# Scan stage: new PSUM places for delta and the transposes, and a later start for the weight casts

**Trace summary.** One profiled execution on the slowest core, in us unless ns is written; L12 is line 12 of the kernel. 1 busy time (PEld: TensorE's weight loads), 2 busy tenths in 40 slices (PEclk: granted clock), 3 DMA queues, 4 the chain that ended last, 5 costly groups with the idle time before them and its releaser, 6 DMA issues.

```text
span 3581.2 us, 40417 instructions; the slowest of 8 cores (3561.4 to 3581.2 us)
## 1 busy us (share of the span) xinstructions
PE 3035.1 (85%) x14026; PEld 1471.8 (41%) x14224; DVE 1345.9 (38%) x1833; ACT 1148.9 (32%) x1519; POOL 987.1 (28%) x707
## 2 busy tenths in 40 slices
PE   1668889888786799999998968774878999999899
PEld 0223333333372345555543423221833555555444
DVE  1556777777742221111111225666433111111122
ACT  1357777777531122222221112220321122222211
POOL 1245555555406421111106500000021011111073
PEclk8779998999858999999998989887589999999999
DMA  9279984773276479999975220000211788898663
GB/s 146 105 116 157 152 127 74 109 107 58 41 143 189 140 252 312 312 315 316 315 242 187 71 95 0 1 1 1 72 71 45 246 320 309 322 309 315 234 197 107
DMA packets 113859, 593.47 MB, mean 166 GB/s; under 512 B 10459, under 2 KB 34331, under 8 KB 92155
## 3 DMA queue, kind: packets, MB, share of 16 engines
q0 software_dynamic: 37040, 406.15, 42.9%
q1 hardware_dynamic: 52990, 172.61, 15.8%
q10 hardware_dynamic: 23632, 12.12, 1.5%
HBM read 557.95 MB, written 162.19 MB: 201 GB/s over the span
## 4 chain that ended last, share of the span: by engine, by line
PE 77%; DVE 9%; issue 3%; DMA 3%; ACT 3%; POOL 2%; another core or an unknown queue 2%; SPq 0%; DVEq 0%; ACTq 0%; POOLq 0%
PE psum L602 12%; PE psum L983 11%; PE psum L1165 9%; PE psum L1149 9%; PE psum L1137 9%; PE psum L999 6%; PE psum L1372 5%; PE psum L832 2%; PE psum L1167 2%; PE psum L1151 2%; PE psum L571 2%; PE psum L841 1%; PE psum L1396 1%; PE psum L1114 1%
## 5 line engine op out<-in xcount | busy, mean ns | idle before, releaser
L983 PE MATMUL psum<-XNT,FWR 128*128 128x512 bf16 x2006 | 470.1, 395 | 109.7 <-DVE PRB L1042 70.4
L769 POOL TENSOR_TENSOR RING<-RING,CBT 128x1024 f32<-128x1024 f32 x160 | 339.8, 2135 | 286.5 <-ACT RING L665 272.3
L602 PE MATMUL psum<-RING,DIAG 128*128 128x512 f32 x640 | 325.7, 643 | 57.4 <-POOL RING L769 57.3
L1182 ACT ACTIVATE HB<-psum,RT 128x256 bf16<-128x256 f32 x368 | 174.6, 474 | 609.5 <-PE psum L1137 609.2
L983 PEld LDWEIGHTS psum<-XNT,FWR 128*128 128x128 bf16 x2048 | 205.8, 101 | 371.1 <-issue 147.9
L1165 PE MATMUL psum<-FWR,HB 128*128 128x512 bf16 x1426 | 339.6, 380 | 2.4
L1149 PE MATMUL psum<-FWR,XST 128*128 128x512 bf16 x1426 | 339.3, 380 | 2.4
L704 DVE SCALAR_TENSOR_TENSOR RING<-psum,CF,RING 128x1024 f32<-128x1024 f32 x256 | 319.2, 1278 | 54.1 <-ACT RING L651 51.4
L1061 POOL DMA_INDIRECT FWR<-w1b,RTI x46 | 43.3, 940 | 1074.4 <-DVE RT L929 583.7
L1137 PE MATMUL psum<-XST,FWR 128*128 128x256 bf16 x2944 | 332.9, 273 | 3.3 <-DVE XST L1196 3.1
L1196 DVE COPY XST<-psum 128x1024 bf16<-128x1024 bf16 x92 | 59.2, 686 | 708.0 <-PE psum L1114 708.0
(11 more groups left out here) (182 smaller groups left out, 3319.7 us busy)
## 6 DMA issues: line engine op xcount, KB each, us to landing
yd<-YS SPq DMA_DIRECT2D x92, 512.0 KB, 6.5
FWR<-swb SPq DMA_DIRECT2D x12, 2048.0 KB, 20.8
XSL<-xsd SPq DMA_DIRECT2D x46, 512.0 KB, 18.6
w1b<-fW POOLq DMA_DIRECT2D x8, 2048.0 KB, 24.4
w3b<-fW POOLq DMA_DIRECT2D x8, 2048.0 KB, 24.6
w2b<-fW POOLq DMA_DIRECT2D x8, 2048.0 KB, 24.2
WFB<-bW SPq DMA_DIRECT2D x32, 512.0 KB, 5.3
swb<-fSw POOLq DMA_DIRECT2D x6, 2048.0 KB, 60.9
```

Of the source, the lines that this page charges most:

```text
L602: m = e.matmul(PS[0][:, j * 512:(j + 1) * 512], stationary, what[:, j * 512:(j + 1) * 512], start=first, stop=last)
L769: po.inc(e.tensor_tensor(r[:, :], r[:, :], CBT[:, i * 1024:(i + 1) * 1024], ALU.mult), "p", q)
L983: mm = e.matmul(bank(2 * m + ic % 2), w[m][:, kc * 1024 + ic * 128:kc * 1024 + (ic + 1) * 128], XNT[:, kc * 2048 + tc * 512:kc * 2048 + (t ...
L1182: ac.inc(e.activation(HB[t % 2][:, hc * TILE:(hc + 1) * TILE], bank(2 + hc % 2)[:, 0:TILE], AF.Silu, bias=RT[:, B1S + t * 8 + hc:B1S + t * ...
```

**Starting point.**

| what | value |
|---|---|
| median of 3 runs | 3579.72 us |
| profiled execution, its time / its span | 3582.8 / 3581.2 us |
| cores of the profiled execution, spans | 3561.4 to 3581.2 us |
| first stage: z of chunk 0 starts at | 199.8 us |
| scan: last residual add ends at | 958.9 us |
| PE busy, 600 to 900 us | 268.3 of 300 us |
| DVE, ACT, POOL busy, 600 to 900 us | 222.2, 220.7, 173.0 us |
| moved by DMA, 100 to 112 us / 112 to 155 us | 362 / 28 GB/s |
| DMA of tile DIAG (stores and loads), to 230 us, issue to landing | 2.9 min, 3.0 median, 58.9 max us |

**Reference program.**

```python
lifted = tanh(relu(x @ Wl1 + bl1) @ Wl2 + bl2)
x_trans = relu(concat([x, lifted]) @ Wf1 + bf1) @ Wf2 + bf2
Bm = x_trans @ W2 + b2; Cm = x_trans @ W3 + b3        # 16 wide
delta = softplus(x_trans @ W1 + b1)
dA = exp(-celu(delta[..., None] * A))
h_new = dA * state_init + x_trans[..., None] * delta[..., None] * Bm[..., None, :]
output = einsum('bln,bldn->bld', Cm, h_new)
x = x + output
```

**Modification.** z of the chunks goes alternately to PS[1] and PS[3], and the copy of delta overwrites it there; x_trans and the transposes go to PS[2], which they share with C's spread. With that, z of the next chunk moves from after state 6 to after state 1, relu from 8 to 5, delta on ScalarE from 9 to 8 and on GpSimd from 10 to 9, and the copy of delta from the head of the chunk to state 12 of the chunk before. The ten GpSimd states now include 0 to 3. W1 and the casts are issued only when all four pieces of x have landed, and five casts are queued there in place of three.

```diff
-POOL_N = (1, 2, 4, 6, 7, 9, 10, 12, 14, 15)
-DVE_N = (0, 3, 5, 8, 11, 13)
+POOL_N = (0, 1, 2, 3, 5, 7, 9, 11, 13, 15)
+DVE_N = (4, 6, 8, 10, 12, 14)
+CASTS_FIRST = 5
...
             ld_a2.inc(e.dma_start(out=AK[:, 0:1024], in_=dr["aWk"][:, 0:1024]), "all")
+            e.wait_ge(ld_x[3].sem, ld_x[3].of("x"))
             ld_a1.inc(e.dma_start(out=AK[:, 1024:9216].rearrange("p (a b) -> p a b", b=1024),
                                   in_=dr["aWk"][:, 1024:9216].rearrange("p (a b) -> p a b", b=1024)), "all")
-            for b in range(3):
+            for b in range(CASTS_FIRST):
                 cast_block(e, b)
...
+        def zp(k):
+            return PS[1] if k % 2 == 0 else PS[3]
...
                 if k > 1:
-                    e.wait_ge(ve.sem, ve.of("xadd", k - 2))
+                    e.wait_ge(ve.sem, ve.of("mid", 16 * (k - 1) - 1))
...
-                    m = e.matmul(PS[3][:, j * 512:(j + 1) * 512], ak("w1", kc * 1024 + dc * 128, 128),
+                    m = e.matmul(zp(k)[:, j * 512:(j + 1) * 512], ak("w1", kc * 1024 + dc * 128, 128),
...
-                    if n == 3 and k > 0:
+                        i = DVE_N.index(n)
                         e.wait_ge(ve.sem, ve.of("p", q))
+                        if i < 5:
+                            spread(16 * k + DVE_N[i + 1])
+                        elif k < 15:
+                            xt(k + 1)
+                        add(RING[q % RING_A], ID32, n == 0, n == N16 - 1, "acc", q)
+                    if n == 0 and k > 0:
                         turn(k - 1)
-                    if n == 6 and k < 15:
+                    if n == 1 and k < 15:
                         z(k + 1)
-                    if n == 9 and k < 15:
-                        xt(k + 1)
+                    if n == 2:
+                        if k > 0:
+                            e.wait_ge(ve.sem, ve.of("xadd", k - 1))
+                        else:
+                            e.wait_ge(ve.sem, ve.of("t1", 0))
+                        spread(16 * k + DVE_N[0])
...
+            def delta_copy(k):
+                e.wait_ge(po.sem, po.of("del", k))
+                e.wait_ge(ve.sem, ve.of("rz", k))
+                ve.inc(e.tensor_copy(zp(k)[:, :], DEL[k % 2][:, :]), "delp", k)
...
                 if n == 0 and k > 0:
                     copy_out(k - 1)
-                if n == 5 and k > 0:
+                    first_term(k)
+                if n == 2 and k > 0:
                     residual(k - 1)
-                if n == 8 and k < 15:
+                if n == 5 and k < 15:
                     relu(k + 1)
-                if n == 1 and k > 0:
-                    first_term(k)
+                if n == 12 and k < 15:
+                    delta_copy(k + 1)
```

More of the change, by code:

```diff
@@ L576, in xt @@
                 h, dc = k // NCK, k % NCK
-                e.wait_ge(ve.sem, ve.of("rz", k))
                 for j in range(2):
                     o = h * 1024 + j * 512
-                    m = e.matmul(PS[3][:, j * 512:(j + 1) * 512], ak("wf2", dc * 128, 128), H2[:, o:o + 512],
+                    m = e.matmul(PS[2][:, j * 512:(j + 1) * 512], ak("wf2", dc * 128, 128), H2[:, o:o + 512],
                                  start=True, stop=True)
@@ L588, in turn @@
                 for t in range(NCK):
-                    m = e.transpose(PS[3][:, t * 128:(t + 1) * 128], OT[:, t * 128:(t + 1) * 128], ID32)
+                    m = e.transpose(PS[2][:, t * 128:(t + 1) * 128], OT[:, t * 128:(t + 1) * 128], ID32)
                 te.inc(m, "turn", k)
@@ L609, in a2_tensor @@
             xt(0)
-            spread(0)
             for k in range(16):
@@ L620, in a2_tensor @@
                         e.wait_ge(po.sem, po.of("p", q))
-                        add(RING[q % RING_A], DIAG[k % 2][:, i * 128:(i + 1) * 128], False, n == N16 - 1, "acc", q)
+                        add(RING[q % RING_A], DIAG[k % 2][:, i * 128:(i + 1) * 128], n == 0, n == N16 - 1, "acc", q)
                     else:
+                        i = DVE_N.index(n)
                         e.wait_ge(ve.sem, ve.of("p", q))
[L625 to L628, removed]
-                    if n == 3 and k > 0:
+                        if i < 5:
[4 more added lines that the diff above has]
+                    if n == 0 and k > 0:
                         turn(k - 1)
-                    if n == 6 and k < 15:
+                    if n == 1 and k < 15:
                         z(k + 1)
-                    if n == 9 and k < 15:
-                        xt(k + 1)
+                    if n == 2:
[4 more added lines that the diff above has]
+                        spread(16 * k + DVE_N[0])
             turn(15)
@@ L665, in a2_scalar @@
                 ac.inc(e.activation(RING[q % RING_A][:, :], RING[q % RING_A][:, :], AF.Exp), "g", q)
-                if q % 16 == 9 and q < 240:
+                if q % 16 == 8 and q < 240:
                     delta(q // 16 + 1)
@@ L677, in relu @@
                     e.wait_ge(te.sem, te.of("turn", k - 2))
-                ve.inc(e.tensor_scalar(DEL[k % 2][:, :], PS[3][:, :], cf(C_AB1 + dc), 0.0, ALU.add, ALU.max), "r", k)
+                ve.inc(e.tensor_scalar(DEL[k % 2][:, :], zp(k)[:, :], cf(C_AB1 + dc), 0.0, ALU.add, ALU.max), "r", k)
                 e.wait_ge(ve.sem, ve.of("r", k))
-                ve.inc(e.scalar_tensor_tensor(OT[:, :], DEL[k % 2][:, :], -2.0, PS[3][:, :], ALU.mult, ALU.add), "rz", k)
+                ve.inc(e.scalar_tensor_tensor(OT[:, :], DEL[k % 2][:, :], -2.0, zp(k)[:, :], ALU.mult, ALU.add), "rz", k)
+            def delta_copy(k):
+                e.wait_ge(po.sem, po.of("del", k))
+                e.wait_ge(ve.sem, ve.of("rz", k))
+                ve.inc(e.tensor_copy(zp(k)[:, :], DEL[k % 2][:, :]), "delp", k)
             def first_term(k):
@@ L688, in first_term @@
                     e.wait_ge(ve.sem, ve.of("oc", k - 1))
-                ve.inc(e.scalar_tensor_tensor(T1[:, :], PS[3][:, :], cf(C_BF2 + dc), DEL[k % 2][:, :],
+                ve.inc(e.scalar_tensor_tensor(T1[:, :], PS[2][:, :], cf(C_BF2 + dc), DEL[k % 2][:, :],
                                               ALU.add, ALU.mult), "t1", k)
@@ L695, in mid @@
                 if n == 0:
[L697 to L700, removed]
                     e.wait_ge(ve.sem, ve.of("delp", k))
@@ L703, in mid @@
                 r = RING[q % RING_A]
-                ve.inc(e.scalar_tensor_tensor(r[:, :], PS[1][:, :], cf(c), r[:, :], ALU.mult, ALU.subtract),
+                ve.inc(e.scalar_tensor_tensor(r[:, :], zp(k)[:, :], cf(c), r[:, :], ALU.mult, ALU.subtract),
                        "mid", q)
@@ L719, in residual @@
                 xs = X[:, h * 8192:(h + 1) * 8192].rearrange("p (t d) -> p t d", d=1024)[:, :, dc * 128:(dc + 1) * 128]
-                ve.inc(e.tensor_tensor(xs, xs, PS[3][:, :].rearrange("p (t d) -> p t d", d=128), ALU.add), "xadd", k)
+                ve.inc(e.tensor_tensor(xs, xs, PS[2][:, :].rearrange("p (t d) -> p t d", d=128), ALU.add), "xadd", k)
             relu(0)
             first_term(0)
+            delta_copy(0)
             for q in range(2):
@@ L759, in a2_gpsimd @@
             first_term(0)
-            b = 3
+            b = CASTS_FIRST
             for q in range(256):
@@ L769, in a2_gpsimd @@
                     po.inc(e.tensor_tensor(r[:, :], r[:, :], CBT[:, i * 1024:(i + 1) * 1024], ALU.mult), "p", q)
-                if n == 10 and k < 15:
+                if n == 9 and k < 15:
                     delta(k + 1)
-                if n == 2 and k > 0:
+                if n == 1 and k > 0:
                     first_term(k)
```

**Estimate beforehand.** DMA was taken to bound the first stage's start and TensorE the scan; 47 us from the start plus 45 us from the scan made 92 us, 2.6%, for 3488 us, range 3445 to 3530.

**After the run.** Change in run time: -1.1%.

The kernel with the change took 3539.55 us (median) beside 3581.97 us before: a ratio of 0.9885, 95% interval 0.9865 to 0.9904, so about 41 us or 1.15% faster. The forecast was 3488 us, range 3445 to 3530.

The account below looks back on a forecast made before the run.

Parts of the forecast that it names:

- the two stretches: First stage and scan, in series, both ending on the path that sets the time; 47 and 45 us won.
- The start: First stage, its start bound by DMA: second piece of x normalized 67 us earlier, 20 us lost, 47 us won.
- The first number: First stage: at 362 GB/s the second piece of x should be normalized from about 32 us, 67 us earlier.
- the 20 us: First stage: estimated loss from W1 and five casts running beside its rest and the diagonals' stores GpSimd waits for.
- the forecast's 92 us: Whole kernel: sum of 47 us from the start and 45 us from the scan, 2.6%.
- the 58.9 us: First stage: longest landing time the forecast gave for the diagonals' stores under load, against 3 us.
- The scan: Scan, limited by TensorE, busy 268 of 300 us: some 51 us of pause should go, counted as 45 us.
- The mechanism: Scan: z five states earlier ends VectorE's wait for z, and so TensorE's 60.1 us of waits for GpSimd's product.
- 3.4 us a chunk: Scan: the some 51 us of TensorE's pause for GpSimd's product expected to go, per chunk.
- the wait for the chunk's output: Scan, end of each chunk: 25.4 us that stays, since state 0 still overwrites PS[0].
- The forecast's rival: Casts hold up GpSimd or diagonals, VectorE and ScalarE limit the scan: about 3575 us; within 2% had 0.32.

**Why the prediction was wrong.**

The direction and the two stretches were right; the size was not: 41 us against 92, because DMA took back most of what the start won, and a part of what the scan won.

**The start: 47 us forecast, 10 measured. This is the main miss.** The forecast let x come 67 us earlier and took off 20 us, because the stores of the diagonals would land later beside the casts. The first number was right: the norm of the second piece of x starts at 33.1 us instead of 99.2, and with the change but no casts in the first stage, z of chunk 0 (the first matrix product of the scan) starts 65.6 us earlier than before (134.1 us instead of 199.7, mean of the cores). The step that failed is the second, the 20 us: with the five casts in that stage z starts only 9.9 us earlier, so the casts cost 56 us. In the kernel with the change the store of the first diagonals held the chain for 38 us, and GpSimd stood 65.8 us in three waits for such stores; without casts most of them land in 3 us and those waits are gone. The forecast gave no sum for its 20 us, which is less than one such wait of up to 29.0 us. The wait recurs: there are two buffers, each pair of diagonals waits for the stores of the pair before, and TensorE's sums and the next matrix products wait behind each. The start's part of the change alone gave about the same, 10.7 us, and without the casts in that stage the whole change took 3486.4 us, a ratio of 0.9735 (0.9640 to 0.9830) to the kernel before: the forecast's 92 us were there to be had.

The forecast also misread a number here. It took the 58.9 us of the kernel before, the slowest of tile DIAG up to 230 us, for a store of the diagonals under load. It was a load: the diagonals of chunk 1, issued at 214.4 us at the head of the scan. The stores, 0 to 197 us, and the loads, 197 to 230 us, taken apart:
```profile
DMA to landing us min/median/max: 2.9/3.0/17.6
```
```profile
DMA to landing us min/median/max: 6.3/32.6/58.9
```
So the trace of before showed no store of diagonals beside a cast (the last of the three casts landed at 93.9 us, the first store was issued at 95.6), and the 58.9 us were a sign of the other miss, the head of the scan.

**It is not the diagonals as such.** With all diagonals stored before the casts were queued the time was about 3543 us, no better: the stage's work was out at 138 us, but the scan waits until everything has landed in DRAM, and three 32 KB stores of bias rows took 52.9 to 107.8 us beside the casts (1.6 us in the kernel before). VectorE waited 65.3 us for the last of them. The small stores landed when casts did: in the kernel with the change the last cast landed at 153.8 to 159.4 us on the eight cores, and the three stores of bias rows, issued some 70 us before, within about a microsecond of it on each core; a store of diagonals queued behind them landed at 160.2 us and ended GpSimd's third wait. So the rest of the stage, 30 us up to z, came only when the casts were done. The change moved the casts and also raised their number from three to five. How the 56 us divide between the two no run shows; in the trace the third cast landed at 123.3 us, the fifth at 158.5.

The Trainium skill, "DMA: Bandwidth & Descriptors", section "Queues, rings and completion order", says that each DMA engine takes its queues in turn, one packet at a time. The trace fits that: the first diagonals' store, issued at 53.6 us, landed at 92.1 us, behind W1 and casts queued at 44 to 47 us of which the last ones took 95 and 111 us, so it landed before four of the five casts queued ahead of it, though it took 38.4 us where it takes 3.0 alone. How long one turn is, no run here shows, and why the bias rows landed only with the last cast stays open.

**The scan: 45 us forecast, 37 us in the mean of the cores.** The mechanism was right: with z five states earlier, TensorE's wait for GpSimd's product fell from 60.1 us to 8.9, and from chunk 4 on a chunk takes 42.9 us instead of 45.9 (mean of the cores). The forecast reckoned 3.4 us a chunk and counted 45 us, 3.0 for each of 15 chunks; 3.0 is what came out. (TensorE now waits 24.8 us in all for VectorE's products before it spreads C; that this is what the 3.4 lacks is argued, not shown.) That the wait for the chunk's output would stay was right: 25.4 us before, 22.8 us after.

What failed is that the forecast carried the gain through all chunks. The 11 steps from chunk 4 to chunk 15 won 33 us, and the rest of the scan only 4. The head of the scan is bound by loads from DRAM: C and the diagonals of chunk 1 come in beside 11.8 MB of zeros and the next casts, and TensorE waited 29.7 us for the diagonals of chunk 1. With the scan's part of the change alone and the zeros queued three chunks later that wait was gone, the scan took 703.0 us instead of 727.7, and the time was 3524.9 us instead of 3553.3. Part of this may have been there to be won before the change too, where the same load took 58.9 us; the zeros moved in that kernel were not run.

**The last core.** The forecast was made from one core. Those loads land on some cores early and on others late (the diagonals of chunk 1 at 253.0 us on core 4, at 290.3 on core 3, the slowest): before, the cores ended the scan within 14 us of each other (956.2 to 970.5 us), with the change within 53 us (886.5 to 939.2 us). In the mean the scan ends 47 us earlier (10 from the start, 37 from the scan), on the last core 31 us; the metric counts the slowest core. What comes behind the scan differs over the cores as well, 2603 to 2622 us before and 2604 to 2621 after, so the slowest core is not always the last of the scan: before, core 7 was the slowest with a scan that ended at 958.9 us. Over all cores the span fell by 53 us in the mean, on the slowest by 38. Why the cores differ no run shows.

The forecast's rival, with a time of about 3575 us, had two conditions. That the queued casts would hold up the first stage was true; that VectorE and ScalarE would take over as limits in the scan, so that hardly anything was kept, was not, as the pace of 42.9 us a chunk shows.

**What to carry to other kernels.**

A transfer moved out of the way of one load goes somewhere: look at what that stretch stores and then waits for. Count how often the delayed store stands in the chain, since a two-buffer loop pays for it at every step, and look for a wait at the stage's end for all that was stored. A gain read from the steady part of a loop is checked against its head, where loads may set the pace, and on the core that ends last.

**What the runs showed that was not expected.**

- Beside queued casts a 32 KB store of short rows took about as long (52.9 to 107.8 us) as the 2 MB casts themselves (35.9 to 108.9 us in the same execution), and the last of both landed within 0.2 us of each other; alone it took 1.6 us.
- Taking five casts out of the first stage and queueing them in the scan cost the scan little: 727.1 us, and 722.8 us with the casts in the first stage, in one execution each. What comes behind the scan took no longer (2606 and 2608 us, mean of the cores).
